# The sum of the rotated keys moves from VectorE to GpSimd in a decoder layer

## The chip, the cores and the metric

The kernel runs on one core of a Trainium2 chip, in a single launch. The metric is the device time of an execution in microseconds; before the change three timed runs gave 455.12, 455.82 and 456.26 us. The core's engines are TensorE (matmul), VectorE, ScalarE and GpSimd, each with an instruction queue of its own; SP issues the DMAs. They wait for each other through semaphores alone, since the program is written engine by engine.

## The reference, cut to what matters

The layer takes `x` (8 batches, 128 tokens, 256 features) and has three parts, each followed by a layer norm of the sum with its input: attention, a time-decay scan over a context (WKV), and a feed-forward whose weights come from splines. The change touches the attention alone:

```
h = x * rsqrt(mean(x*x) + 1e-6) * norm_w
Q, K, V = lora(h, wq..), lora(h, wk..), lora(h, wv..)     # 16 heads of 128; h @ W.T + h @ A.T @ B.T / 16
rotated = concat([-x2, x1])                               # halves of a head's 128 features
Q = Q*cos + rotated(Q)*sin ;  K = K*cos + rotated(K)*sin
attn = softmax(Q K.T / sqrt(128) + mask)                  # causal, window of 64
x = layernorm(x + x + lora(attn V, wo..))
```

All of it is float32. A product of two float32 matrices is made from a high part and a low part of each operand (three matmuls), so many small subtractions `low = value - high` stand beside the matmuls.

## The kernel before, in words

The heads are taken in 8 pairs. A pair has 4 slots `c` = 0 to 3: batches 0 to 3 with the first and the second head, then batches 4 to 7 with both. A slot works on a unit of 4 batches x 128 tokens, so most tiles are 128 x 512. The first pair and the last are written out; the six between are a loop on every engine. The order of an engine's work in a slot is written by hand, in the function `slot` of that engine.

In slot `s`, TensorE projects queries and keys of unit `s` into two of four PSUM banks (`ring`, used in rotation by numbered blocks), makes the scores of unit `s-1`, transposes the probabilities of `s-2`, and projects the output of `s-3`; then come the values (slots 1 and 3), weight corrections, and pieces of spline weights (slot 2).

The rotation is shared out. ScalarE copies a bank into `turned[m]` with its halves exchanged (`halves`, L624 and L625; `m` is 0 for queries, 1 for keys). GpSimd multiplies `turned[m]` by the sine, in place (`sine`, L1271). VectorE multiplies the bank by the cosine into `straight[m]`, which frees the bank (`cosine`, L871), and adds the two into `q_t` or `k_t` (`add_rotated`, L893), for which it waits for the sine, for the cosine, and for the scores that last read that buffer. There are two buffers each of `q_t` and `k_t`, one each of `straight[m]` and `turned[m]`.

VectorE's slot is: the cosine of the queries, the mask and the negative row maximum of the scores of `s-1` (L930, L935), the cosine of the keys, the two sums, the reciprocal of the row sums of `s-1` (L942, after ScalarE's four exponentials), then what the slot has of its own, then the low part of the attention output of `s-2` (`ot_lo`). What slot 1 has of its own are two copies of values (L908) and the low part of the LoRA matrix of the next pair (`lora_low`: `lb`, 32 partitions x 768, both inputs in SBUF); slot 2 has spline weights and their low parts (`fw_lo`); slot 3 has two copies of values, which free banks for the next pair.

GpSimd's slot is: low parts of weights, the two sines, in slot 1 the spline coefficients (L1300), the normalisation of the probabilities of `s-1` (`normalise`, L1281, after the reciprocal), and more low parts (in slot 1 `coef_lo`, L1309, which needs ScalarE's high part). GpSimd reads and writes SBUF only.

Of the kernel before, what the change touches and what calls it, by code (L numbers as in the profile page):

```python
# [23 lines left out]
ALU = mybir.AluOpType  # L24
# [33 lines left out]
BLK_Q = [BLK_Q0, BLK_Q1, BLK_Q2, BLK_Q3]  # L58
BLK_K = [BLK_K0, BLK_K1, BLK_K2, BLK_K3]
# [8 lines left out]
def block_at(p, k):  # L68

    if isinstance(p, int) and p == PAIRS - 1 and k > BLK_LQK0:  # L70
        k -= 1
    return FIRST_BLOCKS + PAIR_BLOCKS * p + k


def mid_at(p, k):
    return FIRST_MIDS + PAIR_MIDS * p + MID[k]
# [11 lines left out]
def wait_for(engine, sem, count):  # L88

    if isinstance(count, int) and count <= 0:  # L90
        return
    engine.wait_ge(sem, count)


def decoder_layer(nc, x, ctx_t, small, consts, lora_a, lora_b, w_qkv, w_o, knots, spline, piece, out):
    with ExitStack() as stack:
        def sb(name, shape, dt=F32):
            return stack.enter_context(nc.sbuf_tensor(name, shape, dt))
# [4 lines left out]
        def sem(name):  # L103
            return stack.enter_context(nc.semaphore(name))
# [24 lines left out]
        straight = [sb(f"straight{n}", [P, GB, T]) for n in range(2)]  # L129
        turned = [sb(f"turned{n}", [P, GB, T]) for n in range(2)]  # L130
        q_t = [sb(f"q_t{n}", [P, GB, T]) for n in range(2)]
        k_t = [sb(f"k_t{n}", [P, GB, T]) for n in range(2)]
# [77 lines left out]
        blk_full, blk_mid, blk_free = sem("blk_full"), sem("blk_mid"), sem("blk_free")  # L210
# [7 lines left out]
        turned_ready, q_ready, k_ready = sem("turned_ready"), sem("q_ready"), sem("k_ready")  # L218
        scores_ready, masked, max_ready, exp_ready = sem("scores_ready"), sem("masked"), sem("max_ready"), sem("exp_ready")
# [633 lines left out]
        def _(dve):  # L853
            v = nc.vector
# [11 lines left out]
            def cosine(p, c, m):  # L866
                k = (BLK_Q, BLK_K)[m][c]

                wait_for(dve, blk_mid, mid_at(p, k) + 1)
                wait_for(dve, (q_ready, k_ready)[m], 4 * p + c)  # L870
                v.tensor_tensor(straight[m][:, :, :], ring[k % RING][:, :].rearrange("p (b t) -> p b t", b=GB),  # L871
                                rope_cos[m].unsqueeze(1).to_broadcast([P, GB, T]), ALU.mult).then_inc(blk_free, 1)
# [10 lines left out]
                wait_for(dve, lb_hi_ready, e + 1)  # L883
                low(lb[32:64, :], lb_raw[32:64, :], lb[32:64, :]).then_inc(lb_ready, 1)

            def add_rotated(u, p, c, m, ready):

                dst = (q_t, k_t)[m][c % 2]
                wait_for(dve, turned_ready, 2 * u + m + 1)
                wait_for(dve, blk_free, block_at(p, (BLK_Q, BLK_K)[m][c]) + 1)  # L890

                wait_for(dve, scores_ready, u - 1)
                v.tensor_tensor(dst[:, :, :], straight[m][:, :, :], turned[m][:, :, :], ALU.add).then_inc(ready, 1)  # L893

            def add_to_acc(u, p, g):

# [28 lines left out]
            def mask_scores(u, par):  # L925


                wait_for(dve, scores_ready, u + 1)
                wait_for(dve, pt_full, u - 1)
                v.tensor_tensor(prob[par][:, :, :], s_bank[:, :].rearrange("p (b t) -> p b t", b=GB),  # L930
                                cst[:, 1, :].unsqueeze(1).to_broadcast([P, GB, T]), ALU.add).then_inc(masked, 1)
                wait_for(dve, masked, u + 1)

                wait_for(dve, exp_ready, u)
                v.tensor_reduce(neg_max[:, :], prob[par][:, :, :], AX.X, ALU.max, negate=True  # L935
                                ).then_inc(max_ready, 1)
# [11 lines left out]
            def slot(s, p, c):  # L948
                static = isinstance(s, int)
                active = not static or s < UNITS  # L950
                last = static and s == UNITS - 1
                if active:
                    cosine(p, c, 0)
                if not static or 0 <= s - 1 < UNITS:
                    mask_scores(s - 1, (c + 1) % 2)
                if active:
                    cosine(p, c, 1)
                    add_rotated(s, p, c, 0, q_ready)
                    add_rotated(s, p, c, 1, k_ready)
                if not static or 0 <= s - 1 < UNITS:  # L960
                    invert_sums(s - 1)
                if last:
                    low_out(s - 2)
                if active:
                    if c == 0:
                        sum_weights(4 * p + 2, 0, BLK_LV, block_at(p, BLK_LV), w_raw[:, 2, :], got_w, 16 * (p + 1))
                    if c in (1, 3):
                        new_values(p, c // 2, 0)
                        new_values(p, c // 2, 1)
                    if c == 2:  # L970
                        sum_weights(4 * p + 3, 1, BLK_LWO, block_at(p, BLK_LWO), wo_raw[:, :], got_wo, 16 * (p + 1))
                    if c == 1:
                        lora_low(p + 1)
                    if c == 2:
                        for w in range(3):
                            second_piece(p, w)
                    if c == 3 and (not static or p + 1 < PAIRS):
                        sum_weights(4 * p + 5, 1, BLK_LQK1, block_at(p, BLK_LQK1), w_raw[:, 1, :], got_w, 16 * (p + 2))
                if c == 0 and (not static or s >= 4):

                    add_to_acc(s - 3, p - 1, 0)
                if (not static or 0 <= s - 2) and not last:
                    low_out(s - 2)
                if active and c == 2 and (not static or p + 1 < PAIRS):
                    sum_weights(4 * p + 4, 0, BLK_LQK0, block_at(p, BLK_LQK0), w_raw[:, 0, :], got_w, 16 * (p + 2))
                if c == 2 and (not static or s >= 4):

                    add_to_acc(s - 3, p - 1, 1)
                if active and c == 2:
                    for w in range(3):  # L990
                        low_spline(p, w)
# [270 lines left out]
        def _(pool):  # L1262
            gp = nc.gpsimd
# [4 lines left out]
            def sine(p, c, m):  # L1268
                s = 4 * p + c
                wait_for(pool, blk_mid, mid_at(p, (BLK_Q, BLK_K)[m][c]) + 1)  # L1270
                gp.tensor_tensor(turned[m][:, :, :], turned[m][:, :, :],  # L1271
                                 rope_sin[m].unsqueeze(1).to_broadcast([P, GB, T]), ALU.mult).then_inc(turned_ready, 1)

            def low_weights(n, parity, dst, high):

                wait_for(pool, w_hi_ready, n + 1)
                gp.tensor_tensor(dst, w_sum[:, parity, :], high.bitcast(F32), ALU.subtract).then_inc(w_ready, 1)  # L1277
# [7 lines left out]
            def slot(s, p, c):  # L1285
                static = isinstance(s, int)
                active = not static or s < UNITS
                if active and c == 0 and (not static or p > 0):
                    low_weights(4 * p + 1, 1, flat3(wqk[1][1][:, :, :]), flat3(wqk[1][0][:, :, :]))
                if c == 3 and (not static or p + 1 < PAIRS):  # L1290
                    low_weights(4 * p + 4, 0, flat3(wqk[0][1][:, :, :]), flat3(wqk[0][0][:, :, :]))
                if active:
                    sine(p, c, 0)
                    sine(p, c, 1)
                if active and c == 1:

                    wait_for(pool, got_knots, 16 * (p + 1))
                    wait_for(pool, got_tab, 48 * (p + 1))
                    wait_for(pool, coef_ready, p)
                    gp.tensor_tensor(coef[:, :, :], spline_tab[:, :, :],  # L1300
                                     knot_rows[:, :].unsqueeze(1).to_broadcast([96, 2, CHUNK]), ALU.mult
                                     ).then_inc(coef_made, 1)
                if not static or 0 <= s - 1 < UNITS:
                    normalise(s - 1, (c + 1) % 2)
                if active and c == 0:
                    low_weights(4 * p + 2, 0, flat3(wv[1][:, :, :]), flat3(wv[0][:, :, :]))
                if active and c == 1:
                    wait_for(pool, coef_hi_ready, p + 1)
                    gp.tensor_tensor(flat3(coef_lo[:, :, :]), flat3(coef[:, :, :]),  # L1309
                                     flat3(coef_hi[:, :, :]).bitcast(F32), ALU.subtract).then_inc(coef_ready, 1)  # L1310
                if active and c == 2:
                    low_weights(4 * p + 3, 1, flat3(wo[1][:, :, :]), flat3(wo[0][:, :, :]))
# [257 lines left out]
```

## Time and profile before

| | |
|---|---|
| timed runs | 455.12, 455.82, 456.26 us |
| span of the profiled execution | 451.3 us (its time is the span and what lies around it, some 4.5 us against the median of the runs) |
| TensorE busy (matmul) | 372.2 us, 82% |
| VectorE busy | 380.1 us, 84% |
| ScalarE busy | 260.4 us, 58% |
| GpSimd busy | 245.6 us, 54% |
| the loop of six pairs | about 56 to 286 us of the span |

"Busy" is the time in which an engine runs an instruction, including any time for which the instruction itself is held up; waiting for a semaphore is idle time. A timeline row gives start, length, engine, line, operation and the tiles; in brackets stands the idle time ahead of it and what ended that. Consecutive instructions of one kind are merged into one row with a count.

### The profile page before, as it was taken

Reading aid. Unit: us, or ns where it says so; the run is one execution under the profiler, and the core shown is the slowest. Engines: PE = TensorE matmul, PEld = TensorE weight load, DVE = VectorE, ACT = ScalarE, POOL = GpSimd, SP = SyncE. Lnnn points to the kernel's source line nnn. Section 1 sums busy time; section 2 is a strip of 40 time slices with the busy share of each in tenths; the row PEclk is TensorE's granted clock in tenths of the full one; section 3 lists DMA queues with packets and bytes.
Section 4 is the critical chain, followed back from the end, with each engine's and each line's share of the span. In section 5 each row is a group of like instructions: output and inputs, shape, how many; then the busy total and the mean of one; then the engine's idle time right before and its main releaser. Section 6 shows DMA issues by size and latency. Waiting matters only on the chain. (4 is left out here: it accounts for less than half of the span.)

```text
span 451.3 us, 7985 instructions
## 1 busy us (share of the span) xinstructions
PE 372.2 (82%) x2384; PEld 333.3 (74%) x2384; DVE 380.1 (84%) x588; ACT 260.4 (58%) x637; POOL 245.6 (54%) x202
## 2 busy tenths in 40 slices
PE   0786999989989989998998997999720298969993
PEld 0574999969979878997997987898620286858883
DVE  1679899979989996998997899999799999985534
ACT  4565777667858756766884875678243075212220
POOL 2365667547647645754763764585235429941422
PEclk9998999989999999999998999999985578998998
DMA  8711121102201201210210120000000000000101
GB/s 239 217 70 54 36 71 54 37 0 96 61 0 70 76 12 39 83 35 0 96 61 0 70 68 19 1 1 1 1 0 0 0 1 1 0 1 0 48 0 47
DMA packets 9794, 18.81 MB, mean 42 GB/s; under 512 B 1648, under 2 KB 5616, under 8 KB 9776
## 3 DMA queue, kind: packets, MB, share of 16 engines
q1 hardware_dynamic: 9344, 18.00, 12.8%
q10 hardware_dynamic: 432, 0.59, 0.4%
q8 instruction: 9, 0.15, 0.1%
q14 instruction: 9, 0.07, 0.1%
HBM read 17.53 MB, written 1.05 MB: 41 GB/s over the span
## 5 line engine op out<-in xcount | busy, mean ns | idle before, releaser
L1271 POOL TENSOR_TENSOR turned<-turned,cst 128x512 f32<-128x512 f32 x64 | 85.5, 1351 | 18.2 <-ACT turned L625 17.7
L645 ACT ACTIVATE prob<-prob,neg_max 128x128 f32<-128x128 f32 x128 | 49.8, 391 | 38.4 <-DVE neg_max L935 38.4
L1281 POOL TENSOR_TENSOR prob<-prob,row_inv 128x512 f32<-128x512 f32 x32 | 33.3, 1042 | 66.7 <-DVE row_inv L942 66.7
L337 PE MATMUL ring<-xt_hi,wqk_hi 128*128 128x512 f32 x128 | 55.7, 435 | 15.5 <-DVE v_now L908 13.3
L871 DVE TENSOR_TENSOR straight<-ring,cst 128x512 f32<-128x512 f32 x64 | 43.7, 682 | 16.1 <-ACT turned L625 16.1
L338 PE MATMUL ring<-xt_lo,wqk_hi 128*128 128x512 f32 x128 | 53.0, 414 | 0.0
L339 PE MATMUL ring<-xt_hi,wqk_lo 128*128 128x512 f32 x128 | 52.6, 411 | 0.0
L624 ACT ACTIVATE turned<-ring 64x512 f32<-64x512 f32 x64 | 38.1, 595 | 14.1 <-PE ring L339 12.3
L337 PEld LDWEIGHTS ring<-xt_hi,wqk_hi 128*128 128x128 f32 x128 | 25.6, 200 | 22.0 <-DVE v_now L908 12.0
L337 PE MATMUL wo_bank<-wo_hi,ot_hi 128*128 128x256 f32 x128 | 38.8, 303 | 3.3 <-DVE ot_lo L864 3.3
L625 ACT ACTIVATE turned<-ring 64x512 f32<-64x512 f32 x64 | 37.8, 590 | 0.7
L337 PE MATMUL ring<-wv_hi,xt_hi 128*128 128x256 f32 x128 | 35.9, 281 | 1.4 <-POOL wv_lo L1277 1.4
L430 PE MATMUL to_bank<-pt,v_now 128*128 128x128 f32 x256 | 35.2, 281 | 1.5 <-ACT pt L667 1.5
L339 PE MATMUL wo_bank<-wo_hi,ot_lo 128*128 128x256 f32 x128 | 36.1, 282 | 0.0
L338 PE MATMUL wo_bank<-wo_lo,ot_hi 128*128 128x256 f32 x128 | 36.1, 282 | 0.0
L412 PEld LDWEIGHTS s_bank<-k_t,q_t 128*128 128x128 f32 x256 | 33.3, 191 | 3.6 <-issue 1.0
L339 PE MATMUL ring<-wv_hi,xt_lo 128*128 128x256 f32 x128 | 35.8, 280 | 0.0
L338 PE MATMUL ring<-wv_lo,xt_hi 128*128 128x256 f32 x128 | 35.7, 279 | 0.0
L430 PEld LDWEIGHTS to_bank<-pt,v_now 128*128 128x128 f32 x256 | 32.7, 196 | 2.8 <-ACT pt L667 2.0
L1277 POOL TENSOR_TENSOR wqk_lo<-w_sum,wqk_hi 128x512 fp32r<-128x512 f32 x15 | 19.4, 1294 | 27.2 <-ACT wqk_hi L630 21.2
L412 PE MATMUL s_bank<-k_t,q_t 128*128 128x128 f32 x256 | 33.8, 275 | 0.1
L825 ACT ACTIVATE v_now<-ring 128x512 f32<-128x512 f32 x16 | 9.6, 598 | 38.8 <-PE ring L339 38.8
(170 smaller groups left out, 1156.6 us busy)
## 6 DMA issues: line engine op xcount, KB each, us to landing
w_raw<-in_w_qkv_dram SPq DMA_DIRECT2D x8, 768.0 KB, 4.1
lb_raw<-in_lora_b_dram SPq DMA_DIRECT2D x27, 96.0 KB, 2.1
wo_raw<-in_w_o_dram SPq DMA_DIRECT2D x8, 256.0 KB, 2.6
spline_tab<-in_spline_dram SPq DMA_DIRECT2D x24, 64.0 KB, 1.8
x_raw<-in_x_dram SPq DMA_DIRECT2D x2, 512.0 KB, 7.1
second<-in_piece_dram SPq DMA_DIRECT2D x8, 128.0 KB, 2.1
v_t<-in_ctx_t_dram SPq DMA_DIRECT2D x1, 1024.0 KB, 11.9
knot_rows<-in_knots_dram SPq DMA_DIRECT2D x8, 96.0 KB, 1.9
```

Of the source, the lines that this page charges most:

```text
L337: pe.matmul(dst, lh, rh, start=first, stop=False, skip_group_check=True)
L338: pe.matmul(dst, lh, rl, start=False, stop=False, skip_group_check=True)
L339: return pe.matmul(dst, ll, rh, start=False, stop=last, skip_group_check=True)
L412: mm = pe.matmul(s_bank[:, T * b:T * b + T], q_t[par][:, b, :], k_t[par][:, b, :], start=True, stop=True)
L430: mm = pe.matmul(to_bank[:, T * b:T * b + T], v_now[g][:, b, DH * hh:DH * hh + DH], pt[:, b, :], start=True, stop=True)
L624: copy(flat[0:64, :], bank[64:128, :], ACT.Copy)
L625: copy(flat[64:128, :], bank[0:64, :], ACT.Copy).then_inc(blk_mid, 1)
L645: ins = copy(prob[par][:, b, :], prob[par][:, b, :], ACT.Exp, bias=neg_max[:, b:b + 1], scale=1.0, accum_out=row_sum[:, b:b + 1])
L871: v.tensor_tensor(straight[m][:, :, :], ring[k % RING][:, :].rearrange("p (b t) -> p b t", b=GB), rope_cos[m].unsqueeze(1).to_broadcast([P ...
L1271: gp.tensor_tensor(turned[m][:, :, :], turned[m][:, :, :], rope_sin[m].unsqueeze(1).to_broadcast([P, GB, T]), ALU.mult).then_inc(turned_re ...
L1277: gp.tensor_tensor(dst, w_sum[:, parity, :], high.bitcast(F32), ALU.subtract).then_inc(w_ready, 1)
L1281: gp.tensor_tensor(prob[par][:, :, :], prob[par][:, :, :], row_inv[:, :].unsqueeze(2).to_broadcast([P, GB, T]), ALU.mult).then_inc(prob_re ...
```

## The change

The sum of the keys is taken out of VectorE's slot and put into GpSimd's, behind the two sines. It waits for the same three things: the sine's product, the cosine's product (through the semaphore that frees the bank), and the scores that last read the buffer. The sum of the queries stays where it was. No DMA, tile or matmul changes.

```diff
-            def add_rotated(u, p, c, m, ready):
+            def add_rotated_q(u, p, c):
-                dst = (q_t, k_t)[m][c % 2]
-                wait_for(dve, turned_ready, 2 * u + m + 1)
-                wait_for(dve, blk_free, block_at(p, (BLK_Q, BLK_K)[m][c]) + 1)
+                wait_for(dve, turned_ready, 2 * u + 1)
+                wait_for(dve, blk_free, block_at(p, BLK_Q[c]) + 1)
                 wait_for(dve, scores_ready, u - 1)
-                v.tensor_tensor(dst[:, :, :], straight[m][:, :, :], turned[m][:, :, :], ALU.add).then_inc(ready, 1)
+                v.tensor_tensor(q_t[c % 2][:, :, :], straight[0][:, :, :], turned[0][:, :, :], ALU.add).then_inc(q_ready, 1)
...
                     cosine(p, c, 1)
-                    add_rotated(s, p, c, 0, q_ready)
-                    add_rotated(s, p, c, 1, k_ready)
+                    add_rotated_q(s, p, c)
...
+            def add_rotated_k(u, p, c):
+                wait_for(pool, turned_ready, 2 * u + 2)
+                wait_for(pool, blk_free, block_at(p, BLK_K[c]) + 1)
+                wait_for(pool, scores_ready, u - 1)
+                gp.tensor_tensor(k_t[c % 2][:, :, :], straight[1][:, :, :], turned[1][:, :, :], ALU.add).then_inc(k_ready, 1)
...
                 if active:
                     sine(p, c, 0)
                     sine(p, c, 1)
+                    add_rotated_k(s, p, c)
```

## Rows read from the trace of the kernel before

**Rows 1.** The page's first line.
```profile
span 451.3 us, 7985 instructions
```

**Rows 2.** Waits, 60 to 330 us: waiting engine and line, releaser: total us, times, longest.
```profile
DVE straight L871 <- ACT turned L625: 14.3, 12, 2.6
PE ring L337 <- DVE v_now L908: 13.3, 6, 2.3
```

**Rows 3.** Timeline of VectorE (DVE), slot 1 of a loop pair into slot 2.
```profile
144.30 0.68 DVE L893 TENSOR_TENSOR q_t<-straight,turned 128x512 f32<-128x512 f32 x1
144.90 1.79 DVE L893 TENSOR_TENSOR k_t<-straight,turned 128x512 f32<-128x512 f32 x1
146.61 0.17 DVE L942 RECIPROCAL row_inv<-row_sum 128x4 f32<-128x4 f32 x1
...
147.98 1.97 DVE L864 TENSOR_TENSOR lb<-lb_raw,lb 32x768 fp32r<-32x768 f32 x1
...
150.59 0.68 DVE L871 TENSOR_TENSOR straight<-ring,cst 128x512 f32<-128x512 f32 x1
151.19 0.68 DVE L930 TENSOR_TENSOR prob<-s_bank,cst 128x512 f32<-128x512 f32 x1
```

**Rows 4.** Instructions of VectorE grouped by line and shape: busy us, mean ns.
```profile
L893 DVE TENSOR_TENSOR k_t<-straight,turned 128x512 f32<-128x512 f32 x32 | 30.7, 958 | 0.0
```

**Rows 5.** Timeline of GpSimd (POOL), the same slot and the next sines.
```profile
144.32 1.81 POOL L1300 TENSOR_TENSOR coef<-spline_tab,knot_rows 96x512 f32<-96x512 f32 x1
146.86 1.04 POOL L1281 TENSOR_TENSOR prob<-prob,row_inv 128x512 f32<-128x512 f32 x1 [0.72 <-DVE row_inv L942]
147.85 1.29 POOL L1309 TENSOR_TENSOR coef_lo<-coef,coef_hi 96x512 fp32r<-96x512 f32 x1
150.04 2.61 POOL L1271 TENSOR_TENSOR turned<-turned,cst 128x512 f32<-128x512 f32 x2 [0.90 <-ACT turned L625]
```

**Rows 6.** One line's instructions: shortest, median and longest in ns, first and last start.
```profile
L935 DVE TENSOR_REDUCE neg_max<-prob x32: 685/686/689, 31.5 to 318.5; 128x4 f32<-128x512 f32 x32
```

**Rows 7.** Timeline of slot 2: the last exponential's accumulator read, and the reciprocal.
```profile
154.09 0.19 ACT L645 ACTIVATION_READ_ACCUMULATOR prob<-prob,neg_max 128x1 f32 x1
...
154.31 0.18 DVE L942 RECIPROCAL row_inv<-row_sum 128x4 f32<-128x4 f32 x1
```

**Rows 8.** Timeline of ScalarE (ACT), slot 1 into slot 2.
```profile
145.28 0.19 ACT L645 ACTIVATION_READ_ACCUMULATOR prob<-prob,neg_max 128x1 f32 x1
...
146.24 0.63 ACT L696 ACTIVATE coef_hi<-coef 96x512 fp32r<-96x512 f32 x1
...
149.37 0.59 ACT L625 ACTIVATE turned<-ring 64x512 f32<-64x512 f32 x1
```

**Rows 9.** Timeline of TensorE (PE): the last matmul of the values, and slot 2's scores.
```profile
146.08 0.28 PE L339 MATMUL ring<-wv_hi,xt_lo 128*128 128x256 f32 x1
...
149.88 1.05 PE L412 MATMUL s_bank<-k_t,q_t 128*128 128x128 f32 x8
```

**Rows 10.** Instructions of GpSimd by line and shape: an addition of the later stage.
```profile
L1398 POOL TENSOR_TENSOR turned<-turned,pt 128x512 f32<-128x512 f32 x2 | 2.6, 1276 | 0.3
```

**Rows 11.** Timeline of the first pair, slot 1 into slot 2.
```profile
36.23 1.27 POOL L1309 TENSOR_TENSOR coef_lo<-coef,coef_hi 96x512 fp32r<-96x512 f32 x1
36.36 4.39 DVE L864 TENSOR_TENSOR lb<-lb_raw,lb 32x768 fp32r<-32x768 f32 x1
37.46 2.48 POOL L1271 TENSOR_TENSOR turned<-turned,cst 128x512 f32<-128x512 f32 x2
...
40.81 0.39 PE L368 MATMUL ring<-la,lb 96*128 96x256 f32 x1 [3.82 <-DVE lb L864]
```

**Rows 12.** Timeline at the turn from slot 2 to slot 3.
```profile
158.82 1.28 POOL L1277 TENSOR_TENSOR wqk_lo<-w_sum,wqk_hi 128x512 fp32r<-128x512 f32 x1 [1.51 <-ACT wqk_hi L630]
159.14 1.25 DVE L864 TENSOR_TENSOR fw_lo<-made,fw_hi 128x256 f32 x1
160.06 1.49 POOL L1271 TENSOR_TENSOR turned<-turned,cst 128x512 f32<-128x512 f32 x1
```

## The prediction

> **What bounds the kernel now.** I read the page's head first (the span), then the list of waits over the attention loop, then the timelines of VectorE, GpSimd, ScalarE and TensorE through one slot, and last the few places in which VectorE and GpSimd hinder each other. The span is 451.3 us [rows 1]; the median of the three timed runs is 455.82 us, so some 4.5 us lie around the span. The change leaves that part alone, so I work in the span and add it again.
>
> In the loop each pair of heads takes about 38 us, and the waits show a ring of two engines [rows 2]: TensorE stands still at six pair starts, 13.3 us in all, until VectorE has copied the values out of the ring of banks; VectorE stands still 12 times, 14.3 us in all, until ScalarE has copied a projection that TensorE made. Between those points each is busy without a gap. So one stretch of VectorE decides a pair's length: from slot 1 (second slot of the pair), where it last waits for TensorE, through slots 2 and 3 up to the copy of the values. Time saved or lost there moves the next pair; in slot 0 VectorE has time to spare.
>
> In slot 1 [rows 3] four things have to be seen. The sum of the queries takes 0.68 us. The sum of the keys takes 1.79 us, against a mean of 958 ns over all 32 [rows 4]: GpSimd's spline coefficients started 0.02 us after the queries' sum [rows 5], and the keys' sum ends only 0.56 us after they do. The reciprocal of the row sums follows, then the two copies of values, then the subtraction that makes the low part of the LoRA matrix (`lb`, 32 partitions), which takes 1.97 us and ends 0.81 us after GpSimd's `coef_lo`. So a VectorE instruction with two SBUF inputs and a GpSimd instruction don't run together here: one waits for the other's whole length. An instruction with one SBUF input isn't held: the reduction takes 685 to 689 ns in all 32 places, GpSimd busy or not [rows 6]; the mask, with one input in PSUM, takes 0.68 us beside a sine [rows 3, 5].
>
> **The change part by part.** VectorE loses 32 additions. Their worth is what the next instruction on VectorE can do with the time, and that instruction, the reciprocal, waits for ScalarE's exponentials. In slot 2 the last accumulator read of the exponentials ends at 154.28 and the reciprocal starts at 154.31 [rows 7]: there the 0.60 us of the addition only covered a wait that now shows itself. Slots 0 and 3 issue the same order, so I price the removal at nothing in slots 0, 2 and 3, where 24 of the 32 sit. The cover was that addition itself; if the reciprocal wakes late, it costs up to 0.08 us each time, the delay with which GpSimd's sine starts at 150.04 after ScalarE's copy ended at 149.96 [rows 5, 8].
>
> In slot 1 something does come free. The exponentials end at 145.47 [rows 8], so the reciprocal can go at 145.50 instead of 146.61. The second value bank is complete on TensorE at about 146.36 [rows 9], so the second copy runs from about 146.4 and the `lb` subtraction can be issued at about 147.0 instead of 147.98. That is a gain of 1.0 us up to there.
>
> GpSimd gains 32 additions of 128x512. No addition of these operands is in the trace; the nearest is its own addition in the later stage, 1276 ns [rows 10]. The ends are 1.04 us (`normalise`) and 1.81 us (the coefficients, with a wait for VectorE inside) [rows 5]. I take 1.28, the row of the same operation; at 1.04 the sum below ends at 457.5, at 1.81 it turns into rival 3. The new wait on the keys' cosine holds up what is queued behind it on GpSimd: in slot 1 the coefficients, the normalisation and `coef_lo`. Step by step: VectorE's sum of the queries starts at 144.30 as before and holds GpSimd for 0.53 us (1.81 less 1.28), so the new addition runs from 144.84 to 146.12, the coefficients to 147.37, the normalisation to 148.37, `coef_lo` (whose ScalarE input, 0.63 us behind the coefficients, is there by 148.1) to 149.62; each overlaps its forerunner by 0.04 us, as those of before do [rows 5]. Before, `coef_lo` ended at 149.14. GpSimd had idle gaps of 0.72 and 0.90 us in this slot; the first is now filled, and of the second 0.42 us are left until the next sine at 150.04.
>
> So the `lb` subtraction is issued 1.0 us earlier, but into an unbroken run of three GpSimd instructions. Does it get in between two of them? The first pair shows the same instruction in the same position: issued at 36.36, it ended at 40.75, 0.81 us after a run of `coef_lo` and two sines; neither of the two boundaries in between let it in [rows 11]. By that it starts here at 149.62 and ends at 150.43, against 149.95 before: 0.48 us later. The subtraction of `ot_lo` and the queries' cosine of slot 2 follow at once as now, so the cosine comes at 151.07 instead of 150.59, the mask likewise 0.48 later (TensorE's scores end at 150.93 [rows 9], so it is VectorE that is late), and nothing up to the copies of values in slot 3 has slack. The sine at 150.04 waits until about 150.4; its product is read only after 153, so that is free.
>
> Other things that move and cost nothing: the keys come 0.6 us later in slots 0, 2 and 3, but TensorE reads them a slot on (those of 144.90 are read at 149.88 [rows 3, 9]). The normalisation ends about 0.5 us later everywhere; its transpose is a slot away too. The coefficients end 1.24 us later, which delays SP's next spline loads and with `lb` its next LoRA load by 0.5; both have most of a pair to land.
>
> In the first pair TensorE waits 3.82 us for the `lb` part [rows 11]. There GpSimd's run gets 1.28 longer, loses its gap of about 0.7, and starts about 0.6 earlier, since VectorE is done with slot 0 one addition sooner. I take zero, with 0.6 to either side. The sum: 7 pairs x 0.48 = 3.4 us, span 454.7, with the 4.5 around it 459.2 us.
>
> **A rule of the Trainium skill, weighed.** Three subtractions of spline weights were also caught in a GpSimd run: the first, 128 partitions, was issued at 159.14 during a GpSimd product of 158.82 to 160.10, ended at 160.39, and the sine that started at 160.06 took 1.49 us [rows 12]: here VectorE did get in at a boundary. The Trainium skill, page "SBUF — State Buffer", section "Who interferes with whom", says that the pair of ports shared by the two engines is an exclusive lock, taken by whichever instruction issues first, for its whole length. The spline subtraction agrees with it [rows 12]; the one of `lb` does not at its two boundaries [rows 11]. By that rule the `lb` subtraction would go first at 147.37, which is the first rival.
>
> **The rivals.** (1) The other side of no change, decided at 147.37: `lb` gets in at the boundary behind the coefficients. It then runs 147.37 to 148.2, `ot_lo` waits for ScalarE (148.8), the cosine for its projection (149.96), and the mask for the scores: 151.06 (scores at 150.93 and a wake-up of some 0.1) instead of 151.19, so 0.13 us gained per pair, 0.9 in seven, because TensorE is the limit right behind. In the first pair it would spare most of the 3.82 us for which TensorE waits there; I take off 0.6 for the sines, which its 0.81 us then push back, so 3.2 remain. Together 4.1: 451.7 us. For it speaks the spline subtraction [rows 12], against it the very instruction [rows 11]. (2) It gets in only within the loop, or the 0.48 is absorbed: between -0.9 and +1 us, about 455.5. For it: a boundary behind the coefficients or the normalisation isn't in the first pair's case [rows 11]. (3) The gap is missed: if GpSimd's run in slot 1 grows by more than the 0.42 us left, it meets the ready sine, and `lb` waits for both sines (until 152.65 [rows 5]), ending at 153.46: 3.5 us late in each pair, 7 times, 24.6 us, 480 us. It decides at an addition of 1.70 us instead of 1.28; the 1.81 of the coefficients shows that such lengths occur [rows 5], but only with a wait that I have counted already.
>
> **How the numbers follow.** Mine 0.64, rival 1 0.18, rival 2 0.09, rival 3 0.09. Mine alone spans 457.9 (first pair 0.6 better, run 0.1 shorter in each pair) to 460.9 (first pair 0.6 worse, late wake-ups 14 x 0.08). The range of 451.0 to 462.0 takes in rivals 1 and 2 and leaves out rival 3. A change of 0.3%, 1.4 us, is about what a measurement of this kernel can tell from none. Faster: rival 1 and a little of rival 2, 0.20. The same: most of rival 2 and the lower edge of mine, 0.13. Slower: 0.67.
>
> **What would show it.** In the changed profile the keys' sum stands on GpSimd at about 1.28 us; the reciprocal shows a wait for ScalarE in slots 0, 2 and 3; the `lb` subtraction in slot 1 is longer, about 3.4 us (147.0 to 150.4), and still ends 0.81 us after a GpSimd instruction; the pair takes about 0.5 us more; TensorE's wait at the pair starts stays near 2.2 us. I am wrong if `lb` shortens below 1.97 (rival 1), if it passes 6 us in the loop (rival 3), or if the mask of slot 2 doesn't follow it.

## The result, and the profile after

The changed kernel takes 450.0 us (median of four runs, 448.23 to 451.6) against 455.76 us (four runs, 455.12 to 456.26): a ratio of 0.9885, 95% interval 0.9853 to 0.9917, so 5.2 us faster by the ratio (all differences below are taken from the ratios). The forecast was 459.2 us; what happened in the loop is the first rival, down to its mechanism, and its 451.7 us lies 1.7 us above the median.

The page of the changed kernel: its first line and the row of the moved addition (busy us, mean ns | idle before).

```profile
span 449.6 us, 7979 instructions
...
L1278 POOL TENSOR_TENSOR k_t<-straight,turned 128x512 f32<-128x512 f32 x32 | 51.4, 1605 | 27.3 <-DVE straight L871 24.5
```

The 32 additions stand on GpSimd, at a mean of 1.6 us, any time for which VectorE held them up included, where VectorE took 0.96 [rows 4]. The span is only 1.7 us shorter than that of before [rows 1], less than the runs differ; the part on hardware below has the reason. The execution of this profile took 451.39 us, so 1.8 us lie around its span; the listed runs of the kernel before have 2.0 (456.83 us with a span of 454.8). The 4.5 us of the forecast compared the median of three runs with the span of another, quicker execution, so the two spans set a quick execution of the kernel before against one of the two longer executions of the changed kernel.

Waits of the changed kernel over the attention loop, 60 to 330 us (total us, times, longest).

```profile
DVE straight L871 <- ACT turned L625: 19.7, 19, 2.6
DVE row_inv L941 <- ACT prob L645: 14.7, 28, 0.5
PE ring L337 <- DVE v_now L907: 13.2, 6, 2.3
```

The ring of the two engines stands as before: TensorE's wait at six pair starts is 13.2 us against 13.3, and VectorE waits for a projection 19 times instead of 12 [rows 2]. New is the second line: 28 times, four in each of seven pairs, the reciprocal waits some 0.5 us for ScalarE. In slots 0, 2 and 3 that is where VectorE's free time went, as forecast; in slot 1 it is what was left of a longer free time.

Timeline of VectorE in slot 1 of a loop pair of the changed kernel, into slot 2 (start, length in us, what it waited for).

```profile
142.41 0.68 DVE L892 TENSOR_TENSOR q_t<-straight,turned 128x512 f32<-128x512 f32 x1
143.61 0.18 DVE L941 RECIPROCAL row_inv<-row_sum 128x4 f32<-128x4 f32 x1 [0.52 <-ACT prob L645]
143.71 1.50 DVE L907 COPY v_now<-ring 128x512 f32<-128x512 f32 x2
145.25 1.05 DVE L864 TENSOR_TENSOR lb<-lb_raw,lb 32x768 fp32r<-32x768 f32 x1
146.74 0.69 DVE L864 TENSOR_TENSOR ot_lo<-to_bank,ot_hi 128x512 fp32r<-128x512 f32 x1 [0.45 <-ACT ot_hi L673]
148.20 0.69 DVE L871 TENSOR_TENSOR straight<-ring,cst 128x512 f32<-128x512 f32 x1 [0.77 <-ACT turned L625]
149.10 0.69 DVE L929 TENSOR_TENSOR prob<-s_bank,cst 128x512 f32<-128x512 f32 x1 [0.20 <-PE s_bank L412]
```

The same slot on GpSimd.

```profile
142.70 1.55 POOL L1278 TENSOR_TENSOR k_t<-straight,turned 128x512 f32<-128x512 f32 x1 [0.22 <-DVE straight L871]
144.21 1.28 POOL L1307 TENSOR_TENSOR coef<-spline_tab,knot_rows 96x512 f32<-96x512 f32 x1
145.44 1.76 POOL L1287 TENSOR_TENSOR prob<-prob,row_inv 128x512 f32<-128x512 f32 x1
147.16 1.28 POOL L1316 TENSOR_TENSOR coef_lo<-coef,coef_hi 96x512 fp32r<-96x512 f32 x1
```

Read the two together against [rows 3, 5]. The sum of the queries starts at 142.41 here and at 144.30 before, and `lb` at 145.25 against 147.98: 2.84 us behind that sum instead of 3.68, so 0.84 earlier, where 1.0 was forecast. GpSimd's run is unbroken, as forecast. But `lb` takes 1.05 us, not 3.4: it ends at 146.30, and the normalisation that started at 145.44 is the one that takes 1.76 us instead of 1.04. VectorE got in at the boundary behind the coefficients. With the longer normalisation GpSimd's run also meets the next sine (`coef_lo` ends at 148.44, and the sine starts at 148.41 without a wait): the condition of rival 3 came true, and it cost nothing, since `lb` was already through. What VectorE then holds in hand goes into three waits, each for something TensorE has just made: 0.45, 0.77 and 0.20 us. The last stands ahead of the mask of slot 2, which started without one before. The mask starts 6.69 us behind the sum of the queries, 6.89 before: a gain of 0.2 us in the pair.

The first pair, TensorE and VectorE and GpSimd mixed.

```profile
34.32 1.26 POOL L1307 TENSOR_TENSOR coef<-spline_tab,knot_rows 96x512 f32<-96x512 f32 x1
...
35.11 1.29 DVE L864 TENSOR_TENSOR lb<-lb_raw,lb 32x768 fp32r<-32x768 f32 x1
35.55 1.75 POOL L1287 TENSOR_TENSOR prob<-prob,row_inv 128x512 f32<-128x512 f32 x1
...
37.35 0.66 PE L421 MATMUL to_bank<-cst,prob 128*128 128x128 f32 x4 [1.60 <-POOL prob L1287]
37.76 0.48 PE L368 MATMUL ring<-la,lb 96*128 96x256 f32 x2
```

Here `lb` falls from 4.39 to 1.29 us, and TensorE's wait of 3.82 us for it [rows 11] is gone; 1.60 for the normalisation stand in its place. TensorE's product with `lb` starts at 37.76 instead of 40.81. TensorE's first wait for the values, at the next pair start, ends at 89.42 us instead of 92.64, which is 3.2 us, the rival's figure. In order: the kernel before, the changed one, and the one with the first pair's single sum moved (`e3_first`, below), with its window of 40 to 48 us (us, then busy (x) of PE, PEld, DVE, ACT, POOL; PEclk, which is the granted clock of TensorE as a share of the full one; DMA share; GB/s).

```profile
92.64 0.59 PE L337 MATMUL ring<-xt_hi,wqk_hi 128*128 128x512 f32 x1 [2.19 <-DVE v_now L908]
89.42 0.50 PE L337 MATMUL ring<-xt_hi,wqk_hi 128*128 128x512 f32 x1 [2.18 <-DVE v_now L907]
92.65 0.49 PE L342 MATMUL ring<-xt_hi,wqk_hi 128*128 128x512 f32 x1 [2.20 <-DVE v_now L918]
40.00:48.00 8.00, 7.41 (x26) 5.92 (x25) 7.09 (x14) 5.99 (x19) 4.49 (x5) 0.57 0.27 82
```

The third row is a warning. In that execution `lb` is short too (1.30 us at 35.91) and TensorE's wait of 3.82 us is gone, but nothing is gained up to the next pair start: TensorE's granted clock was 0.57 from 40 to 48 us, against 0.79 in the profiled execution of the kernel before. It was the second longest of that kernel's six executions, 452.55 us against a median of 450.72. A position in one execution holds the clock's share as well, so the 3.2 of the rows is not an exact measure; the medians further down are the surer one.

The sum from these rows is 3.2 from the first pair and 0.2 from each of seven others, 4.6 us, of the 5.2 measured.

### The profile page after: what moved, and what is told of

Read it like the earlier page. It is cut to its first block and busy times, and to the rows that moved or that the text cites. A ratio compares the mean times of both kernels' runs of the same rounds, so it can differ in the third digit from the quotient of the medians.

```text
span 449.6 us, 7979 instructions
## 1 busy us (share of the span) xinstructions
PE 371.8 (83%) x2384; PEld 334.1 (74%) x2384; DVE 348.4 (77%) x556; ACT 259.9 (58%) x637; POOL 296.7 (66%) x234
## 3 DMA queue, kind: packets, MB, share of 16 engines
q1 hardware_dynamic: 9344, 18.00, 13.2%
HBM read 17.53 MB, written 1.05 MB: 41 GB/s over the span
## 5 line engine op out<-in xcount | busy, mean ns | idle before, releaser
L1278 POOL TENSOR_TENSOR k_t<-straight,turned 128x512 f32<-128x512 f32 x32 | 51.4, 1605 | 27.3 <-DVE straight L871 24.5
L337 PE MATMUL ring<-xt_hi,wqk_hi 128*128 128x512 f32 x128 | 56.3, 440 | 15.3 <-DVE v_now L907 13.2
L1287 POOL TENSOR_TENSOR prob<-prob,row_inv 128x512 f32<-128x512 f32 x32 | 38.9, 1215 | 0.0
```

The lines of the kernel that those rows point to most:

```text
L337: pe.matmul(dst, lh, rh, start=first, stop=False, skip_group_check=True)
L1278: gp.tensor_tensor(k_t[c % 2][:, :, :], straight[1][:, :, :], turned[1][:, :, :], ALU.add).then_inc(k_ready, 1)
L1287: gp.tensor_tensor(prob[par][:, :, :], prob[par][:, :, :], row_inv[:, :].unsqueeze(2).to_broadcast([P, GB, T]), ALU.mult).then_inc(prob_re ...
```

## The experiments

**Which part of the change is it?** The first three kernels move only some of the 32 sums. Each has VectorE's own addition back for the others, and a choice:

```
e1:  def keys_on_gpsimd(p, c): return c == 1
e2:  def keys_on_gpsimd(p, c): return c != 1
e3:  def keys_on_gpsimd(p, c): return c == 1 and isinstance(p, int) and p == 0
```

> Only the 8 sums of keys of slot 1 go to GpSimd; the 24 of slots 0, 2 and 3 stay on VectorE. Theory A (the whole gain comes from slot 1, where the keys' sum no longer stands between the coefficients and the low part of lb): the time of the changed kernel, 450 us, ratio 0.988. Rival (VectorE simply has less to do, in each slot alike): a quarter of the gain, 454.3 us, ratio 0.997.

> The reverse: the 24 sums of keys of slots 0, 2 and 3 go to GpSimd, the 8 of slot 1 stay on VectorE. Theory A: no change, 455.8 us within 1.4, since the reciprocal behind the sum waits for the exponentials anyway. Rival (VectorE's load): three quarters of the gain, 451.5 us.

> One single sum of keys goes to GpSimd, that of slot 1 of the first pair; 31 stay. Theory A (in the first pair TensorE waits 3.8 us for lb, which is spared): 3 us less, 452.7 us, ratio 0.993. Rival (the gain is made pair by pair in the loop): no change, 455.7 us.

Measured, beside the kernel before at 454.19 us on the same chip: the eight sums of slot 1 alone 450.71 us, ratio 0.9923 (0.9891 to 0.9955); the other 24 alone 454.83 us, 0.9999 (0.9966 to 1.0031); the single sum of the first pair's slot 1 450.72 us, 0.9926 (0.9896 to 0.9956); that is 3.5, 0 and 3.4 us, each within some 1.5 us. VectorE's `lb` in the kernel with the 24, in the first pair and in one of the loop:

```profile
36.85 4.38 DVE L869 TENSOR_TENSOR lb<-lb_raw,lb 32x768 fp32r<-32x768 f32 x1
...
112.46 1.97 DVE L869 TENSOR_TENSOR lb<-lb_raw,lb 32x768 fp32r<-32x768 f32 x1
```

Twenty-four of the 32 moves change nothing that can be told, as the forecast priced them in slots 0, 2 and 3. One addition of 32 brings 3.4 us. A further kernel gives the complement, all but that one:

```
e6:  31 of 32 sums on GpSimd; the sum of the first pair's slot 1 stays on VectorE
```

> The changed kernel, but the keys' sum of slot 1 of the first pair goes back to VectorE (31 of 32 on GpSimd). Theory: of the gain the 3.2 us of the first pair go again, and what is left are the seven other slots 1, 0.2 us each: about 1.4 us faster than before, ratio 0.997. Rival (the gain is spread over the pairs): 0.989, as the changed kernel.

It took 452.67 us against 454.65, ratio 0.996 (0.9931 to 0.9989), with these two rows for `lb`:

```profile
36.13 4.38 DVE L869 TENSOR_TENSOR lb<-lb_raw,lb 32x768 fp32r<-32x768 f32 x1
...
110.37 1.05 DVE L869 TENSOR_TENSOR lb<-lb_raw,lb 32x768 fp32r<-32x768 f32 x1
```

The 1.8 us saved here and the 3.4 of the first pair make the 5.2 of the whole change. But the seven other sums of slot 1 come out at 1.8 us only in this kernel; the kernels with eight sums and with one differ by 0.1. With intervals of some 1.5 us each, the runs do not settle what the loop's share is; the rows give 0.2 us in a pair. In both places `lb` shortens just where the keys' sum of slot 1 has left VectorE.

**Is it the addition that does it, or what stands behind `lb` on GpSimd?** In the kernel before, `lb` is issued in the first pair during `coef_lo`, with two sines next; in the changed one during the coefficients, with the normalisation next. So no addition was moved at all, and in the first pair's slot 1 alone the normalisation was put behind `coef_lo`:

```
-                    normalise(s - 1, (c + 1) % 2)
+                    if not (static and s == 1):
+                        normalise(s - 1, (c + 1) % 2)
                 ... coef_lo ...
+                    if static and s == 1:
+                        normalise(s - 1, (c + 1) % 2)
```

> The kernel before; in slot 1 of the first pair GpSimd makes the normalisation behind coef_lo instead of ahead of it, so that coef_lo isn't followed by a sine. All sums stay on VectorE. Theory (the 3 us of the first pair were a lost place between coef_lo and the sines): lb takes 2 us there instead of 4.4, and most of the 3.4 us that one moved sum of the first pair gave come without it: 451.5 to 452.5 us, ratio 0.993 to 0.995. Rival (the moved sum itself gave them): no change.

450.19 us against 454.35, ratio 0.9913 (0.9892 to 0.9935). Timeline of its first pair, three engines mixed:

```profile
36.08 1.27 POOL L1310 TENSOR_TENSOR coef_lo<-coef,coef_hi 96x512 fp32r<-96x512 f32 x1 [0.74 <-ACT coef_hi L696]
...
37.18 0.98 DVE L864 TENSOR_TENSOR lb<-lb_raw,lb 32x768 fp32r<-32x768 f32 x1
37.31 1.75 POOL L1281 TENSOR_TENSOR prob<-prob,row_inv 128x512 f32<-128x512 f32 x1
...
39.53 0.48 PE L368 MATMUL ring<-la,lb 96*128 96x256 f32 x2
```

Issued in `coef_lo` as before, though nearer to its end, `lb` is through in 0.98 us with a normalisation behind it. The order of two GpSimd instructions in one slot is worth 4.0 us (3.0 to 4.9), most of the gain of the whole change and more than was expected, with every sum on VectorE. Not all of it is time that TensorE no longer waits for `lb`: in this execution the product with `lb` starts 1.3 us earlier than in the kernel before, since TensorE now waits 2.00 us for the normalisation, and the next pair start comes at 90.69 us, 1.95 earlier. The granted clock is 1.00 from 40 to 48 us here (0.79 before), and of the five stretches from `lb` to `lb` in the loop two are long instead of three; the last section tells of these. So part of the 4.0 us is clock, and how much of it follows from the shorter wait is not shown.

**When does a waiting VectorE instruction get in?** Three kernels append a stage behind the last layer norm: eight runs of six GpSimd products, back to back, with one VectorE instruction of two SBUF inputs that becomes ready during the run. They are longer for the stage, and only the rows count. In the first, the products follow each other without a wait; the VectorE addition varies in partitions and columns, one run has GpSimd on 96 partitions, and two have the sine's table as the second operand.

> The kernel before with a stage of its own behind the last layer norm: eight times GpSimd runs six products back to back from SBUF to SBUF, and VectorE issues one addition with two SBUF inputs during the second of them, with 128, 32 or 64 partitions, 768 or 256 columns; GpSimd's products have 128 partitions, 96, or the sine's broadcast operand. It adds some 70 us of work. Theory A (an exclusive lock in the order of issue): in all eight the addition ends within 0.9 us (768 columns) or 0.4 us (256) of the end of the product during which it was issued. Theory B (a VectorE instruction on 32 of the 128 partitions loses at each boundary): the additions on partitions 32 to 63 and 0 to 31 end only after the sixth product, that on 128 partitions after the second. Theory C (it is the length): all with 768 columns lose, those with 256 get in. Theory D (it is GpSimd's instruction): only the groups with 96 partitions or with the broadcast operand lose.

Two of the eight additions:

```profile
452.28 1.93 DVE L1273 TENSOR_TENSOR acc<-w_raw,w_sum 128x768 f32<-128x768 f32 x1 [1.45 <-POOL scan_bufs L1471]
...
476.67 1.46 DVE L1273 TENSOR_TENSOR acc<-w_raw,w_sum 32x256 f32<-32x256 f32 x1 [6.16 <-POOL scan_bufs L1471]
```

All eight, at 1.46 to 2.00 us, got in at the first boundary. Neither the shape on VectorE nor the length of GpSimd's run keeps one out, nor 96 partitions alone, nor the sine's operand. The second stage copies the first pair's order (products, `coef_lo`, two sines whose wait for ScalarE is over before they come, products) and changes one thing at a time.

```
run   VectorE         behind coef_lo                       ahead of the two
1     lb              sines, their wait over early         coef_lo
2     lb              sines that wait for nothing          coef_lo
3     add 32x768      sines, over early                    coef_lo
4     lb              sines, ScalarE one product later     coef_lo
5     lb              sines, over early                    plain, 128 partitions
6     add 128x256     sines, over early                    coef_lo
7     lb              sines into another tile              coef_lo
8     lb              normalisations, over early           coef_lo
```

> Why did the low part of lb wait through three GpSimd instructions in the first pair of the kernel before (4.39 us), when the first probe let VectorE in behind one? Again a stage behind the last layer norm, with eight runs of six GpSimd instructions, VectorE's issued at the start of the third. Run 1 copies the first pair: coef_lo on 96 partitions, then both sines in place, which wait for ScalarE's copies, done early; VectorE makes lb's low part in place. The others change one thing each: 2 the sines wait for nothing; 3 VectorE adds on 32 partitions into another tile; 4 ScalarE's copies are late; 5 a plain product for coef_lo; 6 VectorE adds on 128 partitions x 256; 7 the sines write another tile; 8 two normalisations for the sines. If it lies in one of these, run 1 shows 4.4 us and the run without it 2.0 (6: 1.5). If all show 2.0, neither shape nor order on the engines decides, and something else of the first pair does.

The eight VectorE instructions, in that order:

```profile
453.82 5.58 DVE L883 TENSOR_TENSOR lb<-lb_raw,lb 32x768 fp32r<-32x768 f32 x1 [2.66 <-POOL scan_bufs L1504]
462.05 2.05 DVE L883 TENSOR_TENSOR lb<-lb_raw,lb 32x768 fp32r<-32x768 f32 x1 [2.65 <-POOL scan_bufs L1504]
472.84 5.65 DVE L1291 TENSOR_TENSOR acc<-w_raw,w_sum 32x768 f32<-32x768 f32 x1 [8.74 <-POOL scan_bufs L1504]
481.14 1.99 DVE L883 TENSOR_TENSOR lb<-lb_raw,lb 32x768 fp32r<-32x768 f32 x1 [2.65 <-POOL scan_bufs L1504]
489.30 1.99 DVE L883 TENSOR_TENSOR lb<-lb_raw,lb 32x768 fp32r<-32x768 f32 x1 [6.16 <-POOL scan_bufs L1504]
497.45 5.12 DVE L1291 TENSOR_TENSOR acc<-w_raw,w_sum 128x256 f32<-128x256 f32 x1 [6.16 <-POOL scan_bufs L1504]
505.23 5.65 DVE L883 TENSOR_TENSOR lb<-lb_raw,lb 32x768 fp32r<-32x768 f32 x1 [2.65 <-POOL scan_bufs L1504]
513.54 1.99 DVE L883 TENSOR_TENSOR lb<-lb_raw,lb 32x768 fp32r<-32x768 f32 x1 [2.65 <-POOL scan_bufs L1504]
```

GpSimd in the first of these runs, from `coef_lo` to the first product of the next:

```profile
453.67 1.26 POOL L1490 TENSOR_TENSOR coef_lo<-coef,coef_hi 96x512 fp32r<-96x512 f32 x1
454.89 2.48 POOL L1497 TENSOR_TENSOR turned<-turned,cst 128x512 f32<-128x512 f32 x2
457.33 1.26 POOL L1504 TENSOR_TENSOR scan_bufs<-v_t 128x512 f32<-128x512 f32 x1
459.54 2.48 POOL L1504 TENSOR_TENSOR scan_bufs<-v_t 128x512 f32<-128x512 f32 x2 [0.94 <-POOL scan_bufs L1504]
```

`lb` passes three boundaries and ends at 459.40, 0.81 us behind the end of the run at 458.59: the same 0.81 as in the kernel [rows 11]. It happens with each of the three VectorE instructions tried (runs 1, 3, 6, and 7 with the sines' output elsewhere). It needs `coef_lo` ahead rather than a plain product on 128 partitions (run 5), and behind it an instruction with a wait that is already over (runs 2 and 4), which is not a normalisation (run 8). The third stage took `coef_lo` and the sines apart. VectorE's part is an addition of 32x768 throughout.

```
run   ahead of the two            the two behind
1     coef_lo                     sines, wait over early
2     plain product, 96 part.     sines, over early
3     subtraction, 128 part.      sines, over early
4     coef_lo                     plain products, over early
5     coef_lo                     one that waits, one that doesn't
6     plain product, 64 part.     sines, over early
7     coef_lo                     normalisation that waits, then a sine
8     plain product, 96 part.     plain products, over early
```

> Eight runs again, to part what the second probe left together; VectorE adds on 32 partitions each time, and ScalarE's copies are done early. 1 coef_lo, then two sines that wait (loses, as there: 5.6 us). One thing changed each: 2 a plain product on 96 partitions for coef_lo; 3 a subtraction on 128; 4 plain products that wait, for the sines; 5 the first sine waits and a plain product without a wait follows; 6 a plain product on 64 partitions for coef_lo; 7 a normalisation that waits for the first sine, then a sine that waits; 8 96 plain, then plain products that wait. Theory (an instruction on fewer than 128 partitions, followed by one that waits for a semaphore already there, and the two engines' lock isn't free in between): 1, 2, 4, 5, 6 and 8 lose (over 4 us), 3 and 7 get in (2.0). Rival (it is coef_lo's subtraction): 2, 6 and 8 get in. Rival (it is the sine): 4 and 8 get in.

The eight additions on VectorE, in order:

```profile
454.01 5.59 DVE L1291 TENSOR_TENSOR acc<-w_raw,w_sum 32x768 f32<-32x768 f32 x1 [2.66 <-POOL scan_bufs L1512]
462.25 5.67 DVE L1291 TENSOR_TENSOR acc<-w_raw,w_sum 32x768 f32<-32x768 f32 x1 [2.65 <-POOL scan_bufs L1512]
470.58 2.00 DVE L1291 TENSOR_TENSOR acc<-w_raw,w_sum 32x768 f32<-32x768 f32 x1 [2.65 <-POOL scan_bufs L1512]
478.73 5.65 DVE L1291 TENSOR_TENSOR acc<-w_raw,w_sum 32x768 f32<-32x768 f32 x1 [6.16 <-POOL scan_bufs L1512]
487.34 5.66 DVE L1291 TENSOR_TENSOR acc<-w_raw,w_sum 32x768 f32<-32x768 f32 x1 [2.96 <-POOL scan_bufs L1512]
495.64 5.65 DVE L1291 TENSOR_TENSOR acc<-w_raw,w_sum 32x768 f32<-32x768 f32 x1 [2.65 <-POOL scan_bufs L1512]
503.94 1.99 DVE L1291 TENSOR_TENSOR acc<-w_raw,w_sum 32x768 f32<-32x768 f32 x1 [2.65 <-POOL scan_bufs L1512]
511.87 5.67 DVE L1291 TENSOR_TENSOR acc<-w_raw,w_sum 32x768 f32<-32x768 f32 x1 [5.93 <-POOL scan_bufs L1512]
```

It isn't `coef_lo` and it isn't the sine: in these runs a GpSimd instruction on 64 or 96 partitions, followed by one on 128 that carries a wait already satisfied, loses VectorE its turn (runs 1, 2, 4, 5, 6, 8). With 128 partitions ahead (run 3), or the normalisation behind (run 7), it gets in. Once the first boundary is lost, the later ones of the run are lost too, up to GpSimd's next pause.

**Is there more in the same place?** VectorE makes the three low parts of the spline weights (`fw_lo`) at the turn from slot 2 to slot 3, in the stretch that decides a pair's length. The last three kernels make them at the end of slot 3 in every pair but the last: on the kernel before (m1), on the changed one (m2), and with only the slot-1 sums moved (m3).

```
+                late = not (static and p == PAIRS - 1)
-                if active and c == 2:
+                if active and c == (3 if late else 2):
                     for w in range(3):
                         low_spline(p, w)
```

> The kernel before with the three subtractions of spline weights (fw_lo) moved from the end of VectorE's slot 2 to the end of its slot 3 (pairs 1 to 7), where it waits for TensorE. In slot 2 they lie in GpSimd's run of wqk_lo and two sines and take 4.3 us instead of 1.3, ahead of the cosine that leads to the copies of values. Theory (that stretch sets the pair's length): TensorE's wait of 2.2 us at the pair starts goes, and with it the fall of the granted clock behind it; 7 x 2 to 3 us, 434 to 440 us. Rival (TensorE's own work bounds the pair): under 5 us gained.

> The same move in the changed kernel. Theory: the two gains add, since they lie in different slots: 3 to 5 us under the run without GpSimd's sums of keys, 430 to 436 us. Rival: GpSimd, now with 66% of the span, gets in the way of the moved subtractions; no better than that run.

> The late spline subtractions with only the 8 sums of slot 1 on GpSimd. Theory (the other 24 moves are worth nothing, as in the run that moved them alone): the 444.3 us of the run with all 32, within 1.5. Rival (with the wait at the pair starts gone, VectorE's load counts in all slots): some 2 to 5 us more.

m1 took 451.14 us against 454.65, ratio 0.9921 (0.9889 to 0.9953); m2 444.25 us, 0.9768 (0.9739 to 0.9796); m3 443.33 us against 454.35, 0.9746 (0.9717 to 0.9774). The estimates of 434 to 440 and 430 to 436 for m1 and m2 were far too good, and m1's 3.6 us lies where its rival had it, under 5. In the profiled executions the pairs of the loop did shorten, by 1.1 and 2.6 us where 2 to 3 were expected: from `lb` to `lb` they are 35.73 us in m1, from the second on, against 36.84 and 38.38 before. But the first pair lost 3.8 us, 40.20 against 36.40, and the last stretch 1.1: in the first pair the three low parts (3.42 us at 56.96) come ahead of all that VectorE does in slot 0 of the next pair, and TensorE then waits 1.28 and 1.74 us for VectorE, at 66.47 and 69.33, where it had no wait before. TensorE's largest wait in m3, 60 to 280 us, and a window of 38 us in the loop (us, then busy (x) of PE, PEld, DVE, ACT, POOL; PEclk; DMA share; GB/s) show what bounds it:

```profile
PE to_bank L426 <- DVE ot_lo L869: 7.1, 6, 1.7
```

```profile
88.00:126.00 38.00, 36.93 (x266) 34.28 (x265) 33.26 (x55) 28.71 (x77) 26.41 (x21) 1.00 0.15 47
```

The wait of 2.2 us at each pair start is gone, and with it, from the second pair of the loop on, the fall of the clock that the last section tells of; TensorE is busy for 36.93 of 38 us, and what is left is some 1.2 us per pair for `ot_lo` (7.1 in six). The two changes add: 3.6 and 5.2 alone, 10.5 together, and the 1.7 above their sum are within the intervals. m3 saves 11.5 us, m2 10.5, with overlapping intervals: the 24 additions left on VectorE cost nothing that can be told, and the rival's 2 to 5 us more are ruled out. They are the fastest kernels here.

## Why the prediction was wrong

**Right.** The bound: the ring of TensorE and VectorE, with one deciding stretch from slot 1 on. The 24 additions at nothing: measured, ratio 0.9999. The reciprocal's new wait for ScalarE, and `lb` issued about 1 us earlier (0.84). GpSimd's run in slot 1 without a break. The worth of `lb` getting in within a loop pair, as rival 1 put it: 0.13 us before TensorE's scores are late (0.2 in the rows). Rival 1's 3.2 us for the first pair agrees with the rows and with the 3.4 of the medians, but in part by luck: what stands against the 3.82 us there is a wait of 1.60 us for the normalisation, not the 0.6 for the sines that it took off, and the clock moves such a figure by more than a microsecond from execution to execution.

**The step that failed** is the answer to "Does it get in between two of them?": "neither of the two boundaries in between let it in. By that it starts here at 149.62 and ends at 150.43". The row was read rightly, the inference from it was not: it was taken for "the same instruction in the same position". The position differs in what stands next to it on GpSimd. In [rows 11] a 96-partition instruction was followed by sines whose inputs had been ready for about 1 us, a pair that the probes show to lose the turn (5.58 us); here the coefficients, also on 96 partitions, are followed by a normalisation, which lets VectorE in (1.99 in the probes, 1.05 in the kernel). The probe with plain products shows that getting in is the usual case, in eight of eight, and [rows 12] had shown it once; rival 1 should have had more than 0.18. It was weighted by the one row of the same instruction, rather than by asking what about that row makes it lose.

**The first pair at zero** fell with the same step: its 3.82 us of TensorE's wait hung on `lb`, which was issued there in the coefficients too, and not in `coef_lo`, once VectorE had one addition less to make.

**Wrong, without weight:** what lies around the span is 1.8 to 2.0 us and not 4.5; the rest is the distance from a quick execution to the median. The forecast stands on the median, so it isn't moved by this. GpSimd's addition was priced well: it ends 1.84 us behind the start of the queries' sum, where 1.82 had been counted.

**Open.** Why fewer than 128 partitions matter, and why a normalisation is excepted, was not settled. Its second operand is one number repeated over a row; whether this is what counts was not tried apart. Open too are the loop's share of the gain, and what part of the first pair's share is clock.

## What to carry to other kernels

Where instructions of two engines hold each other up, look at what is queued on the other engine right behind the instruction in whose shadow yours is issued: one swap of neighbours there was worth 4.0 us of 454, and 24 of the 32 moved additions that looked like the change were worth nothing that could be told. A row that shows an instruction losing is a case, not a rule; look for one that shows it winning, and ask what stands beside each. And when VectorE is relieved, ask per slot what its next instruction waits for: only 8 of 32 removals reached anything that was late.

## What the runs showed of the hardware

In these runs a VectorE instruction of two SBUF inputs that waited for a GpSimd run got in at the next boundary (1.93 to 2.05 us for 768 columns), except behind a GpSimd instruction on 64 or 96 partitions whose follower on 128 carries a wait already satisfied: then it stayed out until GpSimd paused (5.1 to 5.7 us here; the first ended 0.81 us behind the run); with a normalisation as the follower it got in (1.99). The Trainium skill, page "SBUF — State Buffer", section "Who interferes with whom", has the shared ports as a lock that goes to whichever instruction issues first. The boundary behind the coefficients agrees (1.05 us), and so do the 1.99 us of the probes; the 5.58 us of the copied first pair do not, where `lb` stood ready at 453.82 and the sine, which began at 454.89, went first.

At a pair start TensorE waits 2.2 us for the values. Behind some of these waits its clock is at the lower level, behind others not. Two pair starts of the changed kernel (columns as in the windows above):

```profile
165.80:169.80 4.00, 3.99 (x11) 3.20 (x12) 1.75 (x3) 1.56 (x3) 2.04 (x2) 0.61 0.00 0
203.85:207.85 4.00, 4.00 (x22) 3.46 (x23) 2.43 (x4) 2.69 (x5) 2.81 (x3) 1.00 0.00 0
```

In the first the granted clock is 0.61, so mostly the lower level, 1.2 GHz, and TensorE gets through 11 matmuls in 4 us; in the second it is 1.00, the upper level, and it gets through 22. From `lb` to `lb` the pair that holds the first is 38.05 us long, the one with the second 36.64: 1.4 us for a fall. The kernel before shows both lengths as well, 38.38 and 36.84. Of the five stretches from `lb` to `lb` in the loop, three are long in its profiled execution, four in that of the changed kernel. That extra fall takes some 1.4 us of the gain out of the spans. Some 2.0 us more go behind the last `lb`, 1.6 of them in the feed-forward part where the stretch between the same two waits of TensorE is 8.75 us long in the kernel before, at a granted clock of 1.00 (397.27 to 406.02), and 10.33 in the changed one, at 0.83 (393.89 to 404.22). So these two spans differ by 1.7 us and the medians by more. Where the wait at the pair start is gone (m1, m2, m3), the granted clock is 1.00 from 76 to 276 us; from 66 to 76, behind the waits of the first pair of the loop, it is 0.83 in all three.
